# A graph attention layer: four key tiles' shares joined by transposes and a VectorE sum, and reloads issued by Pool

**Trace summary.** One profiled execution on the slowest core, in us unless ns is written; L12 is line 12 of the kernel. 1 busy time (PEld: TensorE's weight loads), 2 busy tenths in 40 slices (PEclk: granted clock), 3 DMA queues, 4 the chain that ended last, 5 costly groups with the idle time before them and its releaser, 6 DMA issues. The chain is left out here.

```text
span 2349.2 us, 50985 instructions
## 1 busy us (share of the span) xinstructions
PE 2293.8 (98%) x20224; PEld 1791.9 (76%) x20224; DVE 1815.7 (77%) x3636; ACT 1898.0 (81%) x2708; POOL 1069.9 (46%) x728
## 2 busy tenths in 40 slices
PE   8799999999999999999899999999999999989997
PEld 4478888888888888888788888888888888756665
DVE  3388888888888888888788888888888888645454
ACT  2189999999999999999899999999999999922221
POOL 5265555555555555543755555555555553000000
PEclk9889999999999999999999999999999999999999
DMA  9932332233333333347432232232322231301110
GB/s 262 317 89 83 87 85 80 81 85 86 86 87 86 87 87 86 87 112 186 119 90 84 81 87 85 84 87 77 87 85 86 77 88 48 93 21 54 54 36 18
DMA packets 163163, 217.24 MB, mean 92 GB/s; under 512 B 18512, under 2 KB 86864, under 8 KB 162416
## 3 DMA queue, kind: packets, MB, share of 16 engines
q1 hardware_dynamic: 161584, 209.66, 31.6%
q0 software_dynamic: 1344, 4.33, 0.6%
HBM read 182.46 MB, written 23.07 MB: 87 GB/s over the span
## 5 line engine op out<-in xcount | busy, mean ns | idle before, releaser
L691 DVE CUSTOM_DVE_ANT_0 exps<-score_ps,mask 128x1024 f32<-128x1024 f32 x1024 | 1227.7, 1218 | 55.4 <-PE score_ps L551 9.2
L131 POOL TENSOR_SCALAR mask<-adj_part 128x512 bf16<-128x512 int32 x512 | 980.1, 1923 | 273.0 <-DMA adj_part<-in_adj 259.6
L663 ACT ACTIVATE exps<-exps,neg_max 128x2048 f32<-128x2048 f32 x512 | 1021.7, 1998 | 21.3 <-DVE neg_max L702 21.3
L575 PE MATMUL turn_ps<-ident,exps 128*128 128x128 f32 x8192 | 1002.2, 275 | 3.8 <-ACT exps L663 2.3
L575 PEld LDWEIGHTS turn_ps<-ident,exps 128*128 128x128 f32 x8192 | 922.6, 142 | 81.3 <-ACT exps L663 4.1
L650 ACT ACTIVATE turned_sb<-turn_ps 128x512 f32<-128x512 f32 x1536 | 822.6, 598 | 122.3 <-PE turn_ps L575 122.3
L551 PE MATMUL score_ps<-k_stack,q_stack 128*128 128x512 f32 x2048 | 642.9, 426 | 14.6 <-DVE part_max L691 7.6
L595 PE MATMUL ctx_ps<-turned_sb,v_sb 128*32 128x256 f32 x8192 | 468.6, 381 | 0.0
L551 PEld LDWEIGHTS score_ps<-k_stack,q_stack 128*128 128x128 f32 x2048 | 339.4, 191 | 106.1 <-issue 58.8
L595 PEld LDWEIGHTS ctx_ps<-turned_sb,v_sb 128*32 128x32 f32 x8192 | 253.1, 110 | 200.4 <-issue 46.2
L716 DVE COPY turned_sb<-turn_ps 128x512 f32<-128x512 f32 x512 | 353.2, 690 | 40.6 <-PE turn_ps L575 12.0
(11 more groups left out here) (56 smaller groups left out, 593.0 us busy)
## 6 DMA issues: line engine op xcount, KB each, us to landing
adj_part<-in_adj SPq DMA_DIRECT2D x496, 256.0 KB, 2.8
q_stack<-q_halves SPq DMA_DIRECT2D x256, 64.0 KB, 2.3
k_stack<-direct SPq DMA_DIRECT2D x64, 128.0 KB, 6.6
q_halves<-halves SPq DMA_DIRECT2D x16, 512.0 KB, 9.0
k_stack<-k_halves SPq DMA_DIRECT2D x16, 512.0 KB, 12.9
x_cols<-in_x_T SPq DMA_DIRECT2D x8, 512.0 KB, 8.8
adj_part<-in_adj POOLq DMA_DIRECT2D x16, 256.0 KB, 6.1
k_halves<-halves SPq DMA_DIRECT2D x8, 512.0 KB, 9.8
```

The lines of the kernel that those rows point to most:

```text
L131: nc.gpsimd.tensor_scalar(mask[buf][:, c * CONV:(c + 1) * CONV], adj_part[c % 2][:, :], 0.0, MASKED, ALU.is_equal, ALU.mult).then_inc(adj_ ...
L575: last = nc.tensor.transpose(turn_ps[n % TURN_BANKS][:, j * P:(j + 1) * P], part[:, kt * P:(kt + 1) * P], ident[:, :])
L663: nc.scalar.activation(exps[s][:, cols], exps[s][:, cols], ACT.Exp, bias=neg_max[:, b, s:s + 1], scale=1.0, accum_out=half_sums[:, b, half ...
L691: nc.vector.tensor_tensor_reduce(out=exps[s][:, part_of(u, k)], in0=score_ps[s][:, :], in1=mask[u // GROUP % 2 * PAIRED + s][:, k * WIDE:( ...
```

**Timings so far.**

| | us |
|---|---|
| median of three runs | 2358.11 |
| lowest and highest | 2355.88, 2359.44 |
| profiled execution, its own time | 2350.95 |
| its span in the profile | 2349.2 |
| PE busy | 2293.8 (98%) |
| ACT busy | 1898.0 (81%) |
| DVE busy | 1815.7 (77%) |
| POOL busy | 1069.9 (46%) |

**Task.**

```python
mask = adj.astype(jnp.float32) + jnp.eye(n, dtype=jnp.float32)
q = (h @ Wq.T + bq).reshape(n, N_HEADS, D_K)   # k, v alike
scores = jnp.einsum('nhd,mhd->hnm', q, k) / jnp.sqrt(jnp.float32(D_K))
scores = jnp.where(mask[None, :, :] == 0, jnp.float32(-1000000000.0), scores)
attn = jax.nn.softmax(scores, axis=-1)
ctx = jnp.einsum('hnm,mhd->nhd', attn, v).reshape(n, D_MODEL)
h1 = _layer_norm(h + ctx @ Wo.T + bo, ln1_g, ln1_b)
ff = jax.nn.relu(h1 @ W1.T + b1) @ W2.T + b2
return _layer_norm(h1 + ff, ln2_g, ln2_b)
```

**Modification.** The product with `fold` becomes two transposes of `ctx_cols` by the unit matrix, one for each query tile. A new VectorE reduction, `add_tiles`, adds the four shares out of PSUM into `ctx_rows`. `weigh(v)` waits for the sum of unit v-1 (`summed`) instead of the copy. The normalizing, once in four units, now reads `ctx_rows` in SBUF and stands behind the first masking of the next unit. The reloads of keys and values at the change of groups move from SyncE's program to Pool's, between the conversions of tiles 32 to 35.

```diff
@@ sync
-                    if pair == TURN:
-                        load_k(0)
-                    if pair == TURN + 1:
-                        load_v(2)
-                        load_v(3)
                     load_tile(PAIRED * pair + 1)
-                    if pair == TURN:
-                        load_k(1)
                     store_pair(pair - 2)
-                    if pair == TURN:
-                        load_v(0)
-                        load_k(2)
-                        load_v(1)
-                        load_k(3)
@@ gpsimd (load_k and load_v as before, with pool in place of sp)
-                for t in range(PAIRED, GROUPS * TILES):
+                for t in range(PAIRED, TILES + 1):
+                    convert_tile(pool, t)
+                for par in range(2):
+                    pool.wait_ge(halves_stored[par], 16 * 3 * BLOCKS // 2)
+                pool.wait_ge(v_stored, 16 * BLOCKS)
+                load_k(0)
+                convert_tile(pool, TILES + 1)
+                load_k(1)
+                load_v(0)
+                load_k(2)
+                load_v(1)
+                load_k(3)
+                load_v(2)
+                convert_tile(pool, TILES + 2)
+                load_v(3)
+                for t in range(TILES + 3, GROUPS * TILES):
                     convert_tile(pool, t)
@@ tensor, weigh
-                        pe.wait_ge(ctx_copied, v)
-                    if v > 0 and v % GROUP == 0:
-                        pe.wait_ge(normed, v // GROUP)
+                        pe.wait_ge(summed, v)
@@ tensor, fold_tiles becomes turn_ctx, at the same place
                     for s in range(PAIRED):
-                        start = (PAIRED + s) * P + v % GROUP * DK
-                        last = nc.tensor.matmul(ctx_ps[:, start:start + DK],
-                                                ctx_cols[:, s * P:(s + 1) * P], fold[:, :], start=True, stop=True)
-                    last.then_inc(folded, 1)
+                        last = nc.tensor.transpose(ctx_ps[:, (PAIRED + s) * P:(PAIRED + s + 1) * P],
+                                                   ctx_cols[:, s * P:(s + 1) * P], ident[:, :])
+                    last.then_inc(ctx_turned, 1)
@@ vector
+                def add_tiles(v):
+                    if not there(v):
+                        return
+                    dve.wait_ge(ctx_turned, v + 1)
+                    if v > 0 and v % GROUP == 0:
+                        dve.wait_ge(ctx_stored, 16 * PAIRED * (v // GROUP))
+                    nc.vector.tensor_reduce(ctx_rows[:, :, v % GROUP, :],
+                                            ctx_ps[:, PAIRED * P:2 * PAIRED * P].rearrange(
+                                                "p (s j d) -> p s d j", s=PAIRED, j=SUB),
+                                            AX.X, ALU.add).then_inc(summed, 1)
@@ vector, normalize
-                    dve.wait_ge(folded, v + 1)
+                    dve.wait_ge(summed, v + 1)
                     dve.wait_ge(inv_ready, v + 1)
-                    if v >= GROUP:
-                        dve.wait_ge(ctx_stored, 16 * PAIRED * (v // GROUP))
-                    nc.vector.tensor_tensor(ctx_rows[:, :, :, :],
-                                            ctx_ps[:, PAIRED * P:2 * PAIRED * P].rearrange(
-                                                "p (s h d) -> p s h d", s=PAIRED, h=GROUP),
+                    nc.vector.tensor_tensor(ctx_rows[:, :, :, :], ctx_rows[:, :, :, :],
                                             inv_sum[:, :, :].unsqueeze(3).to_broadcast([P, PAIRED, GROUP, DK]), ALU.mult).then_inc(normed, 1)
@@ vector, order of the unit
                     find_max(v + 1)
+                    add_tiles(v - 1)
+                    mask_scores(v + 2, 0, 0)
                     normalize(v - 1)
-                    mask_scores(v + 2, 0, 0)
```

More of the change, by code:

```diff
@@ L394, in build_gnn_layer @@
             inv_sum = sb("inv_sum", [P, PAIRED, GROUP])
-            fold = sb("fold", [P, DK])
             ctx_cols = sb("ctx_cols", [P, PAIRED * P])
@@ L416, in build_gnn_layer @@
             ctx_copied = sem("ctx_copied")
-            folded = sem("folded")
-            fold_made = sem("fold_made")
+            ctx_turned = sem("ctx_turned_b")
+            summed = sem("summed")
             sum_found = sem("sum_found")
@@ L450, in _ @@
             def _(sp):
[L451 to L462, removed]
                 def load_tile(t):
@@ L482, in store_pair @@
                                      ctx_rows[:, s, :, :].rearrange("p h d -> p (h d)")).then_inc(ctx_stored, 16)
-                TURN = TILES // PAIRED
-                PAIRS_IN_ALL = GROUPS * TURN
+                PAIRS_IN_ALL = GROUPS * TILES // PAIRED
                 for s in range(PAIRED):
@@ L531, in _, with load_k, load_v @@
             def _(pool):
-                for t in range(PAIRED, GROUPS * TILES):
+                def load_k(h):
+                    pool.wait_ge(scored, scores_of(HALF_UNITS - GROUP + h, PARTS - 1, PAIRED - 1))
+                    rows = ds((GROUP + h) * DK, DK)
+                    for r in range(STACK):
+                        pool.dma_start(k_stack[h][r * DK:(r + 1) * DK, :].bitcast(fp32),
+                                     k_halves[K_HALF[r], rows, :]).then_inc(k_in[h], 16)
+                def load_v(h):
+                    pool.wait_ge(weighed, HALF_UNITS - GROUP + h + 1)
+                    pool.dma_start(v_sb[:, h, :, :], v_late[h]).then_inc(v_in[h], 16)
+                for t in range(PAIRED, TILES + 1):
[14 more added lines that the diff above has]
+                for t in range(TILES + 3, GROUPS * TILES):
                     convert_tile(pool, t)
@@ L600, in weigh, with turn_ctx @@
                     last.then_inc(weighed, 1)
-                def fold_tiles(v):
+                def turn_ctx(v):
                     if not there(v):
                         return
-                    if v == 0:
-                        pe.wait_ge(fold_made, GROUP)
                     pe.wait_ge(ctx_copied, v + 1)
                     for s in range(PAIRED):
-                        start = (PAIRED + s) * P + v % GROUP * DK
-                        last = nc.tensor.matmul(ctx_ps[:, start:start + DK],
-                                                ctx_cols[:, s * P:(s + 1) * P], fold[:, :], start=True, stop=True)
-                    last.then_inc(folded, 1)
+                        last = nc.tensor.transpose(ctx_ps[:, (PAIRED + s) * P:(PAIRED + s + 1) * P],
+                                                   ctx_cols[:, s * P:(s + 1) * P], ident[:, :])
+                    last.then_inc(ctx_turned, 1)
                 for v in range(-2, UNITS + 1):
@@ L623, in _ @@
                     score(v + 1, 2, 1)
-                    fold_tiles(v - 1)
+                    turn_ctx(v - 1)
                     turn(v, 1, 2, 3)
@@ L679, in _ @@
             def _(dve):
-                for j in range(GROUP):
-                    nc.vector.tensor_copy(fold[j * DK:(j + 1) * DK, :],
-                                          ident[j * DK:(j + 1) * DK, j * DK:(j + 1) * DK]).then_inc(fold_made, 1)
                 def mask_scores(u, k, s):
@@ L742, in normalize @@
                         return
-                    dve.wait_ge(folded, v + 1)
+                    dve.wait_ge(summed, v + 1)
                     dve.wait_ge(inv_ready, v + 1)
-                    if v >= GROUP:
-                        dve.wait_ge(ctx_stored, 16 * PAIRED * (v // GROUP))
-                    nc.vector.tensor_tensor(ctx_rows[:, :, :, :],
-                                            ctx_ps[:, PAIRED * P:2 * PAIRED * P].rearrange(
-                                                "p (s h d) -> p s h d", s=PAIRED, h=GROUP),
-                                            inv_sum[:, :, :].unsqueeze(3).to_broadcast([P, PAIRED, GROUP, DK]),
-                                            ALU.mult).then_inc(normed, 1)
+                    nc.vector.tensor_tensor(ctx_rows[:, :, :, :], ctx_rows[:, :, :, :],
+                                            inv_sum[:, :, :].unsqueeze(3).to_broadcast([P, PAIRED, GROUP, DK]), ALU.mult).then_inc(normed, 1)
                 for v in range(-2, UNITS + 1):
```

**Predicted.** The prediction took TensorE to bound the attention stage, with VectorE close behind. From 2358 us it took 5 for shorter units and 7 for the change of groups, giving 2346 us, between 2331 and 2362.

**Outcome.** The kernel now needs 0.67% more time.

| | before | after |
|---|---|---|
| median, us | 2358.04 | 2373.57 |
| lowest and highest, us | 2355.88, 2359.44 | 2368.72, 2374.29 |
| span of the profiled execution, us | 2349.2 | 2366.8 |
| PE busy, us | 2293.8 | 2289.6 |
| DVE busy, us | 1815.7 | 1840.9 |

Both medians are of four runs, so that of the kernel before differs a little from the one of three runs given above. The changed kernel is slower: its time is 1.0067 of that before, with a 95% interval of 1.0055 to 1.0079; the medians differ by 15.5 us. The time forecast was 2346 us, between 2331 and 2362.

What follows compares the result with a forecast made beforehand.

Steps and rivals of the forecast that it cites:

- Two transposes for the fold frees some 0.11 us a unit on TensorE: Attention unit: fold's matmuls hold TensorE 0.36 us, two transposes at most 0.25; 14 us over 128 units if TensorE alone bounds.
- The strided reduction costs as much as a copy of 256 elements, 0.42 us: VectorE behind find_max: the reduction ends near 1012.07, handover about 1012.14, where a faster TensorE would reach the weighing at 1012.04.
- The rival by which the kernel would be slower, a reduction of 0.6 us: VectorE's sum: weighing starts some 0.16 us later each unit, 20 us against 7 regained, about 2371 us; slower given 0.15.
- About 0.04 us a unit survives, 5 us in all: Attention units: part of TensorE's saving survives because VectorE's copies late in the unit wait for turns that come earlier.
- The rest of what TensorE saves turns into a wait on the sum: Before the weighing in each unit: most of the 0.11 us saved becomes waiting for VectorE's new reduction.
- Reloads on Pool's own queue free the adjacency, 7 us gained: Change of groups: SyncE's adjacency loads need not stand behind reloads; TensorE's 6.3 us wait and a little restart regained.
- The remark in the prediction that the queues share bandwidth: Change of groups: reloads on Pool's queue and SyncE's adjacency loads were said to share bandwidth; no size given.
- The normalizing falls where VectorE idles: Every fourth unit: the normalizing falls where VectorE idles before the weighing ends; no time was counted for it.
- The forecast of slower: Whole kernel: slower was given a chance of 0.15, its strongest way a 0.6 us strided reduction, about 2371 us.

**Why the prediction was wrong.**

The main cause of the 15.5 us lost is a wait that the prediction didn't have: the new sum writes into the context rows from the first of four units on, where the normalizing wrote into them only after the fourth, and the store that frees them is issued by SyncE behind the adjacency loads of two more tiles. At the change of groups those loads crawl (one tile's took 42.24 us to be issued, where a quiet tile's took 17.27), so the sum waited 22.0 us for the store, and the weighing, which now waits for the sum, stood 21.91 us; with an earlier stall of 4.68 that is 26.6 us against the one of 6.33 that TensorE stood for a mask before. With just these two stores issued by ScalarE as soon as the rows were ready, the sum waited for no store there, and the time fell from 1.0067 to 1.0013 of the kernel before, about 12.7 us.

Point by point:

- *Two transposes for the fold frees some 0.11 us a unit on TensorE.* They hold it for 0.22 us instead of 0.36, so 0.14.
- *The strided reduction costs as much as a copy of 256 elements, 0.42 us.* It takes 0.41 us. The rival by which the kernel would be slower, a reduction of 0.6 us, did not occur.
- *About 0.04 us a unit survives, 5 us in all.* A unit went from 15.03 to 14.97 us, about 0.06 us or 7 us over 128 units. The size was near.
- *The rest of what TensorE saves turns into a wait on the sum.* That step had the wrong place. With a sum that read a quarter of the data and took 0.21 us the unit still lasted 14.97 us (one execution). The turns late in the unit wait for an exponent: in the kernel before it ended at 1007.52 + 0.21 = 1007.73 us and the weight loads of the turns began at 1007.78; after, it ended at 1006.24 and they began at 1006.29. Both times 0.05 us behind it: what TensorE saved just ahead of that point became waiting at that point, 0.28 us in the row of the weight loads. What survived lies behind it: from these weight loads to the weighing it was 1012.15 - 1007.78 = 4.37 us before and 1010.60 - 1006.29 = 4.31 after.
- *Reloads on Pool's own queue free the adjacency, 7 us gained.* This step had the wrong sign. With the reloads on Pool and the fold product kept, VectorE's wait for the mask grew from 9.2 to 15.4 us, TensorE's from 6.33 to 12.5, and the kernel took 1.0029 of the time before. The prediction took the 34.4 us that Pool waited for an adjacency diagonal for a place in a queue; the bytes in flight were the delay. The diagonal of tile 34 landed 25.3 us after its issue with the reloads in the same queue, and 33.3 us after it with them in another (29.8 when Pool issued them at the old points of the work). When ScalarE issued those two stores and only one key column in eight was reloaded, by Pool and in the same order, such diagonals landed after 3.2 us, neither Pool waited for that of tile 34 nor TensorE for anything from 1000 to 1200 us, and the kernel took 2340.52 us. The section "Issuing engines are not separate DMA queues" of the Trainium skill's page "DMA: Bandwidth & Descriptors" says that transfers started by different engines run on the same 16 transfer engines and interleave; the trace with the reloads on Pool alone agrees that the queues aren't separate paths, with a diagonal issued at 1074.06 us on SyncE's queue that Pool could use only at 1107.45, while the reloads stood in Pool's. How the transfers interleave isn't shown here. The remark in the prediction that the queues share bandwidth had no number in the sum.
- *Why that step even lost:* Pool issues in the order of its program, and the second key reload came 0.9 us after tile 33 was all converted, where SyncE had issued it 4.6 us ahead of that. With the fold product kept and the reloads on Pool, but issued at the old points of the work, the time was 0.9992 of the kernel before (0.9982 to 1.0001).
- *The normalizing falls where VectorE idles.* It caused no wait in the traces. But the prediction looked at where the normalizing went, and not at where its wait for the store went: that line of the diff moved into the sum.

The forecast of slower had been tied to a slow reduction, at about 2371 us. That the measured 2373.57 us lies near it is chance: the reduction was as fast as forecast.

By medians the parts don't add up exactly: the store costs 12.7 us, the order of the reloads 6.7, and the shorter units give back some 7, which makes 12.4 us and not 15.5. About 3 us stay unexplained; executions of one kernel here differ by up to 10 us. In the traces the account of the attention closes. From the first weighing to the last it took 2056.03 - 140.64 = 1915.39 us before and 2073.46 - 141.75 = 1931.71 after, 16.3 us more. The intervals between weighings that stalls had lengthened were 8.1 us over a normal unit before and 31.2 us after, together 23.1 more, and the shorter units give back some 7. With the two stores issued by ScalarE it took 2060.24 - 145.82 = 1914.42 us, about as before.

**What to carry to other kernels.**

When a producer begins to write a buffer earlier, piece by piece, follow the wait that frees the buffer, not only the new instruction: how late the release came before was hidden by how late it was needed. In a program that issues transfers in a fixed order, a small store behind loads that wait for buffers is as late as the slowest of them. Before moving loads to another queue, ask whether the delay is the place in the queue or the bytes in flight, and at what point of its own work the new issuer gets to them.

**What the runs showed of the hardware.**

A stall cost more here than its length. The weighings behind the changed kernel's two stalls of 4.68 and 21.91 us took 6.07 and 4.93 us instead of 3.66, 3.7 us more in all. The granted clock is the last but two of these numbers, which give the changed kernel by stretches (start:end, us, busy us of PE, PEld, DVE, ACT and POOL with counts, granted clock, DMA share, GB/s):

```profile
1060.00:1070.00 10.00, 9.74 (x91) 6.14 (x92) 5.88 (x11) 2.62 (x5) 6.61 (x12) 0.74 0.71 156
...
1140.00:1150.00 10.00, 5.51 (x67) 2.83 (x68) 3.20 (x7) 0.00 (x0) 4.61 (x4) 0.64 0.21 59
1150.00:1160.00 10.00, 10.00 (x79) 8.96 (x78) 9.53 (x17) 7.76 (x14) 0.00 (x0) 1.00 0.12 34
```

The mean clock of the stretch falls to 0.74 and 0.64 where TensorE stood for a part of it or just before, between the level of 1.2 GHz and the full one of 2.4. From 1150 to 1160 us, with TensorE busy throughout, it is 1.00 again.

A small transfer can be late by the bytes of another queue. A 64 KB load of the adjacency on SyncE's queue, 1.9 us from issue to landing in the median of the changed kernel, took 33.3 us while 512 KB reloads were in flight on Pool's queue, and 25.3 us with them ahead of it on its own.

VectorE's reduction over a stride, four elements 32 apart in PSUM to each sum, took 0.41 us for 256 elements, no more than the plain copy of as many (0.42 us); for 64 elements it took 0.21.
